# Linear attention and a routed FFN on one core: loops written out, shorter norm series, and the k sums joined to the attention's state product

### Which function is being tuned?

```python
def _linear_attention(x, Wq, bq, Wk, bk, Wv, bv, Wo, bo):      # 16 heads of 8, D = 128
    v = (x @ Wv + bv).reshape(B, S, H, hd)
    q = elu(x @ Wq + bq).reshape(B, S, H, hd) + 1.0
    k = elu(x @ Wk + bk).reshape(B, S, H, hd) + 1.0
    def step(carry, qkv):                                      # over the S positions
        s, z = carry
        s = s + einsum('bhd,bhm->bhdm', k_i, v_i)
        z = z + k_i
        qs = einsum('bhd,bhdm->bhm', q_i, s)
        qz = einsum('bhd,bhd->bh', q_i, z)[..., None]
        return (s, z), qs / (qz + 1e-06)
    return values @ Wo + bo
def _ffn(x):                                                   # 16 experts, top 1, F = 256
    logits = x @ w_router.T
    mask = one_hot(top_k(logits, 1)); scores = sigmoid(logits) * mask
    gate, up = split(einsum('eth,ehf->etf', scores.T[:, :, None] * x, gate_up_proj), 2)
    shared = silu(x @ w_gate.T) * (x @ w_up.T) @ w_down.T
    return shared + einsum('etf,efh->eth', up * silu(gate), down_proj).sum(0)
x = x + layernorm(_linear_attention(layernorm(x), ...))        # x: 16 x 256 x 128, float32
x = x + layernorm(_ffn(layernorm(x)))
```

### What does the change do?

Three things change. The loops of all engines are written out instead of run as hardware loops with register counters. The norm series has 14 instructions in place of 18, with other constants. In the attention the head outputs are ordered place first (place within the head, then head), with the columns of Wv and the rows of Wo reordered to match, and k stands behind kv as a ninth place: q and k move into the tile kvq, the sums of k land behind those of kv in PSUM (1152 columns), and one product with q and one sum give numerators and denominators together. The s_chain counter becomes semaphores of its own for each event. PSUM is divided so that each half holds 1152 columns of sums and 384 of projections.

```diff
@@ -46,27 +46,15 @@
 def run_steps(eng, body, first, lo, hi, last, unroll, ring):
 
     assert (hi - lo) % unroll == 0 and unroll % ring == 0
-    for s in range(first, lo):
+    for s in range(first, last):
         body(s, s % ring)
-    with eng.Fori(0, (hi - lo) // unroll) as i:
-        for s in range(lo, lo + unroll):
-            body(i * unroll + s, s % ring)
-    for s in range(hi, last):
-        body(s, s % ring)
 
 
 def run_quads(eng, body, first, lo, hi, last):
 
 
     assert (hi - lo) % 2 == 0
-    for q in range(first, lo):
-        for k in range(4):
-            body(q, k, q % 2)
-    with eng.Fori(0, (hi - lo) // 2) as i:
-        for q in range(lo, lo + 2):
-            for k in range(4):
-                body(i * 2 + q, k, q % 2)
-    for q in range(hi, last):
+    for q in range(first, last):
         for k in range(4):
             body(q, k, q % 2)
 
@@ -103,32 +91,37 @@
     tensor, scalar, fused = nc.vector.tensor_tensor, nc.vector.tensor_scalar, nc.vector.scalar_tensor_tensor
     series.wait()
     yield series.done(tensor(t, mean_even, mean_odd, ALU.subtract))
-    yield series.done(tensor(ve, sq_even, sq_odd, ALU.add))
+    yield series.done(fused(out=ve, in0=sq_even, scalar=width * EPS, in1=sq_odd, op0=ALU.add, op1=ALU.add))
+    series.wait()
+    yield series.done(fused(out=t, in0=t, scalar=0.25, in1=t, op0=ALU.mult, op1=ALU.mult))
     yield series.done(tensor(mean2, mean_even, mean_odd, ALU.add))
     series.wait()
-
-    yield series.done(scalar(ve, ve, 1.0 / width, EPS, ALU.mult, ALU.add))
-    yield series.done(fused(out=t, in0=t, scalar=0.25, in1=t, op0=ALU.mult, op1=ALU.mult))
+    yield series.done(fused(out=ve, in0=ve, scalar=1.0 / width, in1=t, op0=ALU.mult, op1=ALU.add))
     series.wait()
-    yield series.done(tensor(ve, ve, t, ALU.add))
+    yield series.done(scalar(y.bitcast(I32), ve.bitcast(I32), -0.5, RSQRT_MAGIC, ALU.mult, ALU.add))
+
     series.wait()
-    yield series.done(scalar(t.bitcast(I32), ve.bitcast(I32), 1, None, ALU.logical_shift_right))
+    yield series.done(tensor(t, y, y, ALU.mult))
     series.wait()
-    yield series.done(scalar(y.bitcast(I32), t.bitcast(I32), -1.0, RSQRT_MAGIC, ALU.mult, ALU.add))
-    for k in range(3):
-        series.wait()
-        yield series.done(tensor(t, y, y, ALU.mult))
-        series.wait()
-        yield series.done(fused(out=t, in0=t, scalar=-0.5, in1=ve, op0=ALU.mult, op1=ALU.mult))
-        series.wait()
-        yield series.done(fused(out=rs if k == 2 else y, in0=t, scalar=1.5, in1=y, op0=ALU.add, op1=ALU.mult))
+    yield series.done(tensor(t, t, ve, ALU.mult))
+    series.wait()
+    yield series.done(fused(out=t, in0=t, scalar=-10.0 / 3.0, in1=t, op0=ALU.add, op1=ALU.mult))
+    series.wait()
+    yield series.done(fused(out=y, in0=t, scalar=5.0, in1=y, op0=ALU.add, op1=ALU.mult))
+
+    series.wait()
+    yield series.done(tensor(t, y, y, ALU.mult))
+    series.wait()
+    yield series.done(fused(out=t, in0=t, scalar=-27.0 / 1024.0, in1=ve, op0=ALU.mult, op1=ALU.mult))
+    series.wait()
+    yield series.done(fused(out=rs, in0=t, scalar=0.5625, in1=y, op0=ALU.add, op1=ALU.mult))
     series.wait()
     yield fused(out=nm, in0=mean2, scalar=-0.5, in1=rs, op0=ALU.mult, op1=ALU.mult)
 
 
-RSTD_STEPS = 17
-BIAS_AT = 14
-NORMS_IN_STEP = (6, 6, 6)
+RSTD_STEPS = 13
+BIAS_AT = 10
+NORMS_IN_STEP = (5, 5, 4)
 ALLOC_STEPS = 17
 
...
-        qk = sb("qk", [P, 4, 2 * D])
         vv = sb("vv", [P, 2, CW])
         qT = sb("qT", [P, D])
         carry = sb("carry", [P, CW])
-        kv = sb("kv", [P, 4, KVW])
-        zq = sb("zq", [P, D])
+        kvq = sb("kvq", [P, 4, KVW + 2 * D])
         den = sb("den", [P, NH])
         rden = sb("rden", [P, NH])
-        prod = sb("prod", [P, KVW])
-        num = sb("num", [P, D])
+        prod = sb("prod", [P, KVW + D])
+        sums = sb("sums", [P, 2, CW])
...
-        pair = [ctx.enter_context(nc.psum_tensor(f"banks{2 * i}", [P, 1024], F32)) for i in range(4)]
-        bank = [pair[i // 2][:, 512 * (i % 2):512 * (i % 2 + 1)] for i in range(8)]
+        trio = [ctx.enter_context(nc.psum_tensor(f"banks{3 * i}", [P, 1536], F32)) for i in range(2)]
+        last_two = ctx.enter_context(nc.psum_tensor("banks6", [P, 1024], F32))
+        bank = [trio[i // 3][:, 512 * (i % 3):512 * (i % 3 + 1)] for i in range(6)]
+        bank += [last_two[:, 0:512], last_two[:, 512:1024]]
 
...
-        ps_qkv = [bank[0], bank[1]]
-        ps_s = [pair[1], pair[2]]
+        ps_s = [trio[0][:, 0:KVW + D], trio[1][:, 0:KVW + D]]
+        ps_qkv = [trio[0][:, KVW + D:KVW + 4 * D], trio[1][:, KVW + D:KVW + 4 * D]]
...
                 pool.wait_ge(s_elu, 2 * (t + 1))
                 at_least(pool, s_att, t - 3)
-                nc.gpsimd.tensor_tensor(qk[:, u, :], ex[:, u % 2, :], rl[:, u % 2, :], ALU.add).then_inc(s_qk, 1)
+                nc.gpsimd.tensor_tensor(kvq[:, u, K0:K0 + 2 * D], ex[:, u % 2, :], rl[:, u % 2, :],
+                                        ALU.add).then_inc(s_qk, 1)
                 pool.wait_ge(s_qk, t + 1)
                 pool.wait_ge(s_v, t + 1)
-                at_least(pool, s_s, t - 2)
-                k = qk[:, u, D:2 * D].rearrange("p (h o d) -> p h o d", h=NH, o=1).to_broadcast([P, NH, HD, HD])
-                v = vv[:, u % 2, 0:D].rearrange("p (h m o) -> p h m o", h=NH, o=1).to_broadcast([P, NH, HD, HD])
-                nc.gpsimd.tensor_tensor(kv[:, u, :].rearrange("p (h m d) -> p h m d", h=NH, m=HD),
+                at_least(pool, s_s, t - 3)
+                k = kvq[:, u, K0:K0 + D].rearrange("p (o h d) -> p o h d", h=NH, o=1).to_broadcast([P, HD, NH, HD])
+                v = vv[:, u % 2, 0:D].rearrange("p (m h o) -> p m h o", h=NH, o=1).to_broadcast([P, HD, NH, HD])
+                nc.gpsimd.tensor_tensor(kvq[:, u, 0:KVW].rearrange("p (m h d) -> p m h d", h=NH, m=HD),
                                         k, v, ALU.mult).then_inc(s_kv, 1)
...
-                multiplied = S_READ[u % 2]
-                if live(t, NT):
-
-                    dve.wait_ge(s_z, t + 1)
-                    nc.vector.tensor_tensor(zq[:], ps_qkv[u % 2][:, 3 * D:4 * D], qk[:, u, 0:D],
-                                            ALU.mult).then_inc(s_chain, 1)
-                    other()
                 if u % 2 == 0 and live(t, NT):
 
-                    nc.vector.tensor_tensor(carry[:], ps_qkv[0][:, 0:CW], head_mask[:], ALU.mult).then_inc(s_chain, 1)
+                    dve.wait_ge(s_z, t // 2 + 1)
+                    nc.vector.tensor_tensor(carry[:], ps_qkv[0][:, 0:CW], head_mask[:], ALU.mult).then_inc(s_carry, 1)
                     other()
                 if live(t - 1, NT):
-                    dve.wait_ge(s_chain, CH * (t - 1) + S_READ[1 - u % 2] + 3)
-                    nc.vector.reciprocal(rden[:], rden[:]).then_inc(s_recip, 1)
+                    dve.wait_ge(s_den, t)
+                    nc.vector.reciprocal(rden[:], den[:]).then_inc(s_recip, 1)
                     other()
                 if live(t, NT):
 
                     dve.wait_ge(s_s, t + 1)
                     nc.vector.tensor_tensor(
-                        prod[:].rearrange("p (h m d) -> p h m d", h=NH, m=HD),
-                        ps_s[u % 2][:].rearrange("p (h m d) -> p h m d", h=NH, m=HD),
-                        qk[:, u, 0:D].rearrange("p (h o d) -> p h o d", h=NH, o=1).to_broadcast([P, NH, HD, HD]),
-                        ALU.mult).then_inc(s_chain, 1)
+                        prod[:].rearrange("p (m c) -> p m c", c=D),
+                        ps_s[u % 2].rearrange("p (m c) -> p m c", c=D),
+                        kvq[:, u, Q0:Q0 + D].rearrange("p (o c) -> p o c", o=1).to_broadcast([P, HD + 1, D]),
+                        ALU.mult).then_inc(s_prod, 1)
                     other()
                 if live(t - 1, NT):
                     dve.wait_ge(s_recip, t)
-                    dve.wait_ge(s_chain, CH * t)
                     at_least(dve, s_att_t, t - 2)
-                    nc.vector.tensor_tensor(att[:, 1 - u % 2, :].rearrange("p (h m) -> p h m", h=NH),
-                                            num[:].rearrange("p (h m) -> p h m", h=NH),
-                                            rden[:].rearrange("p (h o) -> p h o", o=1).to_broadcast([P, NH, HD]),
+                    nc.vector.tensor_tensor(att[:, 1 - u % 2, :].rearrange("p (m h) -> p m h", h=NH),
+                                            sums[:, 1 - u % 2, 0:D].rearrange("p (m h) -> p m h", h=NH),
+                                            rden[:].rearrange("p (o h) -> p o h", o=1).to_broadcast([P, HD, NH]),
                                             ALU.mult).then_inc(s_att, 1)
                     other()
                 if live(t, NT):
-                    dve.wait_ge(s_chain, CH * t + Z_READ[u % 2])
-                    nc.vector.tensor_reduce(den[:], zq[:].rearrange("p (h d) -> p h d", h=NH), AX,
-                                            ALU.add).then_inc(s_chain, 1)
```

(88 more changed lines are left out.)

### What did one profiled run look like?

How to read it: one execution, slowest core, us unless ns; L and a number is a source line. 1 busy time by engine, 2 the same in 40 slices (tenths; PEclk the granted TensorE clock), 3 DMA queues, 4 the chain that set the end, 5 groups by cost and what they waited for, 6 DMA issues and landing times.

```text
span 362.8 us, 7540 instructions
## 1 busy us (share of the span) xinstructions
PE 273.3 (75%) x1493; PEld 191.9 (53%) x1494; DVE 294.9 (81%) x1243; ACT 190.0 (52%) x573; POOL 192.3 (53%) x221
## 2 busy tenths in 40 slices
PE   0358899999999994838798787830999989999100
PEld 0214555565656552524565556520999988888100
DVE  4599899999999999896988986660279999999950
ACT  1623456565656552447556553212899878886000
POOL 5055476777677772200055444471006788887871
PEclk9988899999999997856989998995899999999755
DMA  4999950000000000000011111126950101110000
GB/s 111 317 415 354 348 175 2 3 0 0 0 0 0 0 0 1 0 0 0 3 61 59 59 59 60 59 81 203 356 173 13 32 28 34 36 35 31 25 5 0
DMA packets 20263, 28.45 MB, mean 78 GB/s; under 512 B 2285, under 2 KB 15476, under 8 KB 19856
## 3 DMA queue, kind: packets, MB, share of 16 engines
q1 hardware_dynamic: 16624, 21.57, 17.6%
q0 software_dynamic: 3040, 6.37, 5.1%
q10 hardware_dynamic: 576, 0.26, 0.3%
HBM read 15.57 MB, written 13.60 MB: 80 GB/s over the span
## 4 chain that ended last, share of the span: by engine, by line
PE 52%; DVE 23%; issue 10%; DMA 5%; POOL 3%; ACT 2%; DVEq 1%; SPq 1%; ACTq 1%; POOLq 0%
PE banks L1026 12%; PE banks L1147 12%; PE banks L1155 5%; PE banks L1049 5%; DMA rows<-in_x 4%; PE banks L1141 3%; PE banks L1055 2%; POOL sorted_rows L475 2%; PE banks L1113 2%; PE banks L1014 2%; DVE scratch L122 2%; DVE scratch L120 1%; PE banks L1047 1%; PE banks L1070 1%; DVE prod L735 1%
## 5 line engine op out<-in xcount | busy, mean ns | idle before, releaser
L1026 PE MATMUL banks<-kv,upto 128*128 128x512 f32 x128 | 65.3, 635 | 1.3 <-POOL kv L450 1.3
L450 POOL TENSOR_TENSOR kv<-qk,vv 128x1024 f32<-128x1024 f32 x32 | 62.4, 1950 | 3.2 <-POOL qk L444 1.4
L1147 PE MATMUL banks<-xsT,w_now 128*128 128x128 f32 x376 | 54.4, 289 | 0.5 <-DVE hT_e L965 0.5
L491 POOL DMA_INDIRECT out<-rows,token_i x47 | 46.9, 998 | 11.5 <-issue 11.0
L444 POOL TENSOR_TENSOR qk<-ex,rl 128x256 f32<-128x256 f32 x32 | 23.3, 728 | 54.2 <-ACT ex L549 54.2
L1147 PEld LDWEIGHTS banks<-xsT,w_now 128*128 128x128 f32 x376 | 47.2, 197 | 2.4 <-issue 0.6
L475 POOL DMA_INDIRECT sorted_rows<-rows,slot_i x32 | 31.6, 988 | 31.1 <-DVE slot_i L821 23.4
L735 DVE TENSOR_TENSOR prod<-banks,qk 128x1024 f32<-128x1024 f32 x32 | 38.8, 1211 | 3.1 <-PE banks L1026 1.7
L757 DVE TENSOR_REDUCE num<-prod 128x128 f32<-128x1024 f32 x32 | 38.6, 1208 | 0.0
L965 DVE TENSOR_TENSOR hT_e<-silu_e,banks 128x256 f32<-128x256 f32 x47 | 19.5, 415 | 19.8 <-ACT silu_e L626 17.4
L485 POOL TENSOR_TENSOR rows<-rows,yn 128x128 f32<-128x128 f32 x40 | 18.5, 461 | 31.1 <-DVE yn L957 28.4
(11 more groups left out here) (153 smaller groups left out, 676.8 us busy)
## 6 DMA issues: line engine op xcount, KB each, us to landing
sorted_rows<-rows SPq DMA_DIRECT2D x3, 1950.0 KB, 12.0
rows<-sorted_rows SPq DMA_DIRECT2D x11, 520.0 KB, 5.9
w_exp<-in_gate_up SPq DMA_DIRECT2D x4, 1024.0 KB, 9.4
w_exp_down<-in_down SPq DMA_DIRECT2D x8, 256.0 KB, 8.9
out<-rows,token_i POOLq DMA_INDIRECT x47
rows<-in_x SPq DMA_DIRECT2D x1, 512.0 KB, 9.8
sorted_rows<-rows,slot_i POOLq DMA_INDIRECT x32
rows<-sorted_rows SPq DMA_DIRECT2D x1, 390.0 KB, 5.5
```

The source lines that it names most:

```text
L450: nc.gpsimd.tensor_tensor(kv[:, u, :].rearrange("p (h m d) -> p h m d", h=NH, m=HD), k, v, ALU.mult).then_inc(s_kv, 1)
L491: nc.gpsimd.indirect_dma_start(out=out_rows, out_offset=bass.IndirectOffsetOnAxis(ap=token_i[:, j - 1:j], axis=0), in_=rows[:, j - 1, 0:D] ...
L1026: ins = nc.tensor.matmul(ps_s[u % 2][:, cols], upto[:], kv[:, u, cols], start=True, stop=True)
L1147: ins = nc.tensor.matmul(ps_gue[u % 2][:, c * P:(c + 1) * P], w_now[:, u % 2, c * P:(c + 1) * P], xsT[:, u % 2, :], start=True, stop=True)
```

### How long did it take before?

| What | Value |
|---|---|
| median of 3 runs (lowest to highest) | 365.01 us (364.81 to 367.19) |
| profiled execution: own time, span | 364.67 us, 362.8 us |
| mean granted clock of TensorE | 0.897 |
| busy TensorE, VectorE | 273.3 us (75%), 294.9 us (81%) |
| busy ScalarE, GpSimd | 190.0 us (52%), 192.3 us (53%) |
| share of the chain that ended last: TensorE, VectorE | 52%, 23% |
| state sums on TensorE (line 1026) | 128 x 635 ns |
| prod (line 735), num (line 757) on VectorE | 32 x 1211 ns, 32 x 1208 ns |

### What was expected?

The prediction took attention, with TensorE and VectorE both full, to become a loop of waits between them: 365 + 34 (attention) - 11 (norms and loops) = 388 us; it predicted 387 us, between 375 and 400.

### Faster or slower?

The edit cost 6.9% of the run time.

The kernel got slower: 389.66 us median (387.1 to 392.11, 10 runs) against 364.62 us of the kernel before in the same series, a ratio of 1.0691 with a 95% interval of 1.0647 to 1.0734.

What follows compares the result with a forecast made beforehand.

Steps and rivals of the forecast that it cites:

- the projection of tile t+2 now waits for the product of tile t: Attention stage: the projection waits for the whole product, making a loop per tile of product, projection, sums, product.
- 5.0 us a tile: Attention loop: (3.29 + 3.84)/2 + 1.45 = 5.0 us a tile against 3.75, costing 34 us over about 27 tiles.
- 11 us for norms and loops together: Whole kernel: the gain set against the attention loss, from shorter norm series and written-out loops, about 11 us.
- some 9 for the norms: Routing and expert stages: four instructions fewer per norm series, perhaps 8 us; first and last norms another 1 us.
- 2 to 4 for the loops: All loops: writing them out removes boundary gaps such as 0.35 us in the expert stage, 2 to 4 us in all.
- a lower clock in TensorE's new gaps: Attention stage: TensorE's new gaps could lower its clock and add a few us; no chance of its own given.
- The strongest way to the other side: Attention: TensorE's part shrinks, tile stays at 3.6 us, kernel ends near 350 us; faster by over 1% had chance 0.07.

### Why was the prediction right?

**The main cause.** The change made the next projection wait for a whole product on VectorE, and so turned two engines that ran side by side into two that take turns. Putting that wait alone into the kernel before raised it from 362.78 to 395.0 us (one run). Taking it out of the changed kernel, by making the k sums' 128 columns a short product of their own again, lowered it from 389.66 to 373.73 us (from 1.0691 to 1.0307 of the time of the kernel before, measured beside it each time), and to 354.14 us once a second stall, described below, was removed as well. With the same loops, norms and place-first order, and one sum of 1152 columns, the kernel is then 2.7% faster than before (ratio 0.9727, interval 0.9673 to 0.9782). What the joining of the k sums is worth by itself no run shows: with only the loops written out the kernel before gained 4.7 us, with only the short norms 5.9 us, and these 10.6 us are no less than the 9.0 us gained here (363.18 to 354.14).

**Which wait ends last.** The prediction read from the code that the projection of tile t+2 now waits for the product of tile t, and from the timeline that it had started only 0.13 us after the start of such a product. Both hold. In the changed kernel the product ran from 103.98 for 1.36 us, and the projection began at 105.49 after 1.21 us in which TensorE waited for it. In 45 to 180 us TensorE waited 27 times for the product, 35.7 us in all.

**The size.** Predicted were a product of 1.35 us, hand-overs of 0.1, and an unchanged 3.57 us from projection to next product: 5.0 us a tile, instead of 3.75, and 34 us over about 27 tiles. Measured were a product of 1.36 us, hand-overs of 0.14 to 0.15, and 3.28 and 3.77 us from projection to next product (100.70 to 103.98, 105.49 to 109.26): a pair of tiles of 10.06 us (5.03 a tile), and 34.5 us more from first to last product (163.4 against 128.9). The sum could be done from durations of the trace before, since TensorE's part of the loop hardly shrank when it had the time (3.29 and 3.84 us before).

That the total came out so close is in part luck, since two sizes were off and cancelled. The 3.75 us a tile was read from a pair with a loop boundary in it (101.14 to 108.67); the mean pair of 45 to 125 us took 7.31 us, so 3.65 a tile. A tile of the steady stretch thus lost 1.38 us and not 1.25. But only 24 of the 31 steps from product to product lost that much, 33.2 us together; the first three and the last four lost 1.4 us in all.

Of the 34.5 us the wait alone made 30.9: the kernel before with only the wait moved took 159.8 us from first to last product. Its pair of tiles took 9.64 us where the changed kernel's took 10.06. The difference lies between the start of a product and the start of the projection, 1.28 to 1.29 us against 1.50 to 1.51. Of that, 0.13 us is the wider product; what the other 0.09 us is stays open.

**What comes back.** Predicted were 11 us for norms and loops together: some 9 for the norms, 2 to 4 for the loops. The changed kernel got 7.8: 3.5 in routing and shared FFN, 4.3 in the experts. Alone, in the kernel before, the loops gave 4.7 us (362.78 to 358.11) and the norms 5.9 us (362.78 to 356.86). Their sum, 10.6 us, is near the forecast, but the norms were taken too large and the loops a little too small. Part of the sum does not reach the changed kernel. The norms alone also shortened the attention by 1.3 us. In routing and shared FFN the two changes alone add up to 5.1 us and in the experts to 5.0, more than the 3.5 and 4.3 they gave together; why they do not add up there was not tested. This term was too large by some 3 us.

**What was held possible and did not come.** The prediction allowed a few us for a lower clock in TensorE's new gaps. The granted clock stayed at 1.00, its full speed, in 80 to 120 us, with TensorE busy 30.09 of 40 us. The strongest way to the other side, that TensorE's part of the loop would shrink to VectorE's pace and the kernel end near 350 us, failed: the tile took 5.03 us, because the projection, the output product and the sums of the next tile, 3.3 to 3.8 us of work in order, all lie behind the wait.

**Why the wait is there.** The projection and the k sums lie in one PSUM bank in both kernels. Before, a product of 0.28 us read the k sums at the head of the step, and the bank was free. In the changed kernel the long product reads that bank as its last 128 of 1152 columns. The Trainium skill, "PSUM — Partial Sum Buffer", section "PSUM bank collisions raise a hardware error", says that two engines may not use one bank of the same partitions at once, even at different addresses, and that the hardware does not arbitrate; that explains why the order has to be kept by a semaphore. No run here shows such a collision, since all of them keep the order.

**A second stall, hidden by the first.** The change also split off the odd tiles' denominator as a TENSOR_SCALAR of its own, with input and output in SBUF. With the projection's wait for the whole product removed, this 16-element instruction fell into GpSimd's 1.96 us product and took 1.64 us instead of 0.17 to 0.24: it started at 107.94 and ended at 109.58, GpSimd's product at 109.55. A SCALAR_TENSOR_TENSOR of the same size that reads one operand from PSUM started at 103.65 together with GpSimd's product, and took 0.17 us. Using it in place of the other shortened a pair of tiles from 8.82 to 7.23 us and the kernel from 373.73 to 354.14 us (from 1.0307 to 0.9727 of the time before). Operation and operand changed together, so this run alone does not say which of them sets the instruction free. That input and output lie in SBUF is not enough to be held: a reciprocal of 16 elements from SBUF to SBUF took 0.24 us inside GpSimd's product (104.35, the product from 103.65 to 105.62). The Trainium skill, "SBUF — State Buffer", section "SBUF: two separate sides", states that VectorE and GpSimd share a pair of ports as an exclusive lock, which on VectorE's side an instruction takes in a 2-port mode or with two SBUF inputs, and that the later one blocks fully; the trace agrees, with 1.4 us of blocking in one instruction, but no run here shows in which mode that instruction ran. In the changed kernel itself the stall was mostly not there, because the alternation placed the denominator before GpSimd's product (median 174 ns over 32 instructions; one took 1.94 us).

### What carries over to other kernels?

Before merging two operations, ask which buffer each of them frees and who waits for it: the short one may be what lets the next stage start early, and a saved instruction on a full engine is worth nothing once that engine has to wait. When two engines are full because they overlap, a new wait from one to the other and back can be priced from the old trace: add the durations around the loop and compare with the old period, taken as a mean over many rounds, since a single one may hold a gap of its own. After a stall is taken away, look at the trace again before calling the rest unexplained, since the new timing can put small instructions in the way of another engine.

### What was not expected of the hardware?

In the changed kernel with its product cut in two, a VectorE instruction of 16 elements a partition took 1.64 to 1.97 us on all 16 odd tiles, each time ending with GpSimd's product on SBUF. The profile counts the held time as busy: VectorE showed 39.08 busy us of 40 in 80 to 120 us of that kernel, and no idle time of VectorE points at the cause. What gives it away is one line with a spread from 166 to 1974 ns at a fixed size:

```profile
L761 DVE TENSOR_SCALAR den<-sums x32: 166/938/1974, 29.3 to 177.0; 128x16 f32<-128x16 f32 x32
```

The same sign already stood in the trace of the kernel before, in a milder form. The attention output (att), which has two inputs in SBUF, took 0.52 to 0.69 us the 12 times that it started well inside GpSimd's product, and ended about 0.15 us after it; elsewhere it took 0.28 us:

```profile
L745 DVE TENSOR_TENSOR att<-num,rden x32: 276/283/686, 33.7 to 159.4; 128x128 f32<-128x128 f32 x32
```

```profile
108.41 1.95 POOL L450 TENSOR_TENSOR kv<-qk,vv 128x1024 f32<-128x1024 f32 x1 [0.16 <-POOL qk L444]
...
109.82 0.69 DVE L745 TENSOR_TENSOR att<-num,rden 128x128 f32<-128x128 f32 x1
```
